# A decoder layer's mixture of experts: dense inside the passes, or 39 gathered tiles behind them

### What does this kernel compute?

```python
x1 = layernorm(x + mamba2(x))             # conv of 4 taps, 2 heads of 128, state 64
x2 = layernorm(x1 + cross_attention(x1, ctx))   # 16 heads of 8
p = softmax(x2 @ router_w.T)              # 8 experts
w, e = top_k(p, 2); w = w / w.sum()
y = sum(w[k] * ((silu(x2 @ w1[e[k]].T) * (x2 @ v1[e[k]].T)) @ w2[e[k]]) for k in (0, 1))   # hidden width 256
out = layernorm(x2 + y)
```

### Which lines change?

The units leave the passes. Each pass stores its x2 to DRAM, and beside the router (for `b - 1`) it ranks the tokens of each expert by matmuls with a triangle and adds them, as one-hot rows, into a table of the sorted order. Behind the last pass the kernel plans 39 tiles of 128 rows, each of one expert; GpSimd gathers the rows of a tile from DRAM by index, TensorE reads the tile's expert into a register and addresses the weights with it, and the rows of the result are scattered to DRAM, one for each token and choice. Then they are read back, weighed, summed and normalised for the four sequences.

```diff
+TILES = 2 * NB * L // P + E - 1        # 39
+XG, XS, YS = 8, 4, 4
 # sync engine
-                store(b - 1)
-                total = sp.to_reg(16 * b)
-                sp.wait_ge(stored, total)
-            store(NB - 1)
+                keep(b - 1)             # res[1] (x2) to x2d
+            keep(NB - 1)
+            for i in range(YS):
+                sp.wait_ge(scattered[i], 16 * len(range(i, TILES, YS)))
...
+            for b in range(NB):
+                sp.dma_start(x2s[:, b, :, :], x2_rows[:, b, :, :]).then_inc(back[b], 16)
+                for k in range(2):
+                    sp.dma_start(y01[:, 2 * b + k, :]..., y_rows[:, k, b, :, :]).then_inc(back[b], 16)
+            for b in range(NB):
+                sp.wait_ge(fin["norm"], NT * (b + 1))
+                sp.dma_start(out[:, b, :, :], last_rows[b][:, :, :]).then_inc(stored, 16)
 # TensorE: units(m, ...) out of every place of front(b, m), and
+            def ranks(m):               # before the transpose of x1
+                pe.matmul(o, tri, mask, start=True, stop=False)
+                pe.matmul(o, all1, cm[:, :].unsqueeze(1).broadcast_to([P, NT, E]), start=False, stop=False)
+                for t in range(1, NT):
+                    mm = pe.matmul(o[:, t:, :], all1, mask[:, 0:NT - t, :], start=False, stop=(t == NT - 1))
+            def table(m):               # behind the queries
+                for i in range(2 * NT):
+                    mm = pe.matmul(Y[:, P:2 * P], ohv[:, i, :], ohl[:, i, :], start=(i == 0), stop=(i == 2 * NT - 1))
...
+            def turn(i):
+                pe.wait_ge(gathered[i % XG], 16 * (i // XG + 1))
+                pe.transpose(XT[i % 2][:, 0:P], xg[:, i % XG, :], ident).then_inc(mo["xT"], 1)
+            def up(i):
+                e = pe.value_load(tle[0:1, i:i + 1], min_val=0, max_val=E - 1)
+                at = bass.ds(e * (FC * P), FC * P)
+                pe.matmul(o, xgH[:, i % XS, :], w1H[:, :, at], start=True, stop=False)
+                pe.matmul(o, xgH[:, i % XS, :], w1L[:, :, at], start=False, stop=False)
+                pe.matmul(o, xgL[:, i % XS, :], w1H[:, :, at], start=False, stop=True).then_inc(mo["ab"], 1)
+            def hidden(i):
+                for f in range(FC):
+                    mm = pe.transpose(HT[i % 2][:, f * P:(f + 1) * P], gh[:, i % 2, f * P:(f + 1) * P], ident)
+            def down(i, e):
+                for f in range(FC):
+                    mm = pe.matmul(YB[i % 2][:, 0:D], gt[:, i % 2, f * P:(f + 1) * P],
+                                   w2f[:, bass.ds(e * (FC * D) + f * D, D)], start=(f == 0), stop=(f == FC - 1))
+            for i in range(TILES + 2):
+                if i + 1 < TILES: turn(i + 1)
+                if i < TILES: chosen.append(up(i))
+                if 1 <= i <= TILES: hidden(i - 1)
+                if i >= 2: down(i - 2, chosen[i - 2])
 # ScalarE, of a tile: copy of x's transpose (high part), tanh, copy of the hidden transpose, copy of the result
 # VectorE, of a pass
+                router_weights(m); places(m); marks(m); table_add(m)   # 8 + 9 small steps, 8 one-hot 128x128, one sum
 # VectorE, of a tile: low part of x, (tanh + 1) * a, that * b
 # VectorE, last
+            for b in range(NB):
+                dve.wait_ge(back[b], 48)
+                for k in range(2):
+                    for t in range(NT):
+                        dve.scalar_tensor_tensor(rows[:, t, :], y01[:, 2 * b + k, t * D:(t + 1) * D],
+                                                 gate_s[:, b, t, k:k + 1],
+                                                 rows[:, t, :] if k else x2s[:, b, t, :], ALU.mult, ALU.add)
+                ... bn_stats, bn_aggr, rstd from GpSimd, four tensor_scalar
 # GpSimd
+            def fetch(i):
+                if i >= XG:
+                    pool.wait_ge(mo["xT"], i - XG + 1)
+                pool.indirect_dma_start(out=xg[:, i % XG, :], in_=x2d[:, :],
+                                        in_offset=bass.IndirectOffsetOnAxis(ap=src[:, i:i + 1], axis=0))
+            def send(i):
+                pool.wait_ge(mo["yo"], i + 1)
+                pool.indirect_dma_start(out=yd[:, :], in_=yo[:, i % YS, :],
+                                        out_offset=bass.IndirectOffsetOnAxis(ap=dst[:, i:i + 1], axis=0),
+                                        bounds_check=2 * TOKENS - 1, oob_is_err=False)
+            for i in range(XG):
+                fetch(i)
+            for i in range(TILES):
+                send(i)
+                if i + XG < TILES:
+                    fetch(i + XG)
```

More of the change, by code:

```diff
@@ L41 @@
 U = E * FC
+TILES = 2 * NB * L // P + E - 1
+XG, XS, YS = 8, 4, 4
+TOKENS = NB * L
+COLS = TOKENS // P
+EMPTY = float(4 * TOKENS)
 EPS = 1e-5
@@ L104, in decoder_kernel @@
         ident = con[:, IDENT:IDENT + P]
+        all1 = con[:, ALL1:ALL1 + P]
+        iota_p = con[:, IOTAP:IOTAP + P]
         tri = con[:, TRI:TRI + P]
@@ L154, in decoder_kernel @@
         topf = sb("topf", [P, NT, 8])
-        stage = sb("stage", [P, 8, L])
-        mt_u, mt_h, ye = stage[:, 0:2, :], stage[:, 2:5, :], stage[:, 5:7, :]
+        gate_s = sb("gate_s", [P, NB, NT, 2])
+        rk = sb("rk", [P, 2, NT, E])
+        rr = sb("rr", [P, 2 * NT])
+        ri = sb("ri", [P, 2, 2 * NT], I32)
+        rf = sb("rf", [P, 2, 2 * NT])
+        cm = sb("cm", [P, E])
+        msum = sb("msum", [P, E])
+        vv = sb("vv", [P, 2 * NT])
+        ohl = sb("ohl", [P, 2 * NT, P])
+        ohv = sb("ohv", [P, 2 * NT, P])
+        tab = sb("tab", [P, P])
+        pl = sb("pl", [P, 8, E + 8])
+        ge = sb("ge", [P, 2, TILES, E])
+        tl = sb("tl", [P, 4, TILES])
+        tle = sb("tle", [P, TILES], I32)
+        pick = sb("pick", [P, TILES])
+        vf = sb("vf", [P, 3, TILES])
+        src = sb("src", [P, TILES], U32)
+        dst = sb("dst", [P, TILES], U32)
+        stage = sb("stage", [P, 8, L])
+        moe = stage[:, :, :].rearrange("p a l -> p (a l)")
+        xg = moe[:, 0:XG * P].rearrange("p (a l) -> p a l", a=XG)
+        yo = moe[:, 1024:1024 + YS * D].rearrange("p (a l) -> p a l", a=YS)
+        gu, gh, gt = (moe[:, 1536 + 512 * k:2048 + 512 * k].rearrange("p (a l) -> p a l", a=2) for k in range(3))
+        xgH, xgL = x1H[:, :].rearrange("p (a l) -> p a l", a=XS), x1L[:, :].rearrange("p (a l) -> p a l", a=XS)
+        y01 = pr[:, :, :, :].rearrange("p a j l -> p (a j) l")
+        last_rows = (*res, x1)
         win = gz[:, :, :].rearrange("p h l -> p (h l)")[:, 0:642]
@@ L195, in decoder_kernel @@
             "cs_p", "cs", "end_p", "end_d", "end_exp", "total", "key_p", "key32", "keyH",
-            "keyS", "key_in", "val_p", "val_in", "zero", "sel", "moeH", "moeL", "moeLv", "half")}
+            "keyS", "key_in", "val_p", "val_in", "zero", "sel", "moeH", "moeL", "moeLv", "half", "plan0")}
+        kept = sem("kept")
+        plan, plan_p = sem("plan"), sem("plan_p")
+        gathered = [sem(f"gathered{i}") for i in range(XG)]
+        scattered = [sem(f"scattered{i}") for i in range(YS)]
+        back = [sem(f"back{i}") for i in range(NB)]
+        mo = {n: sem(f"mo_{n}") for n in ("xT", "xH", "xL", "ab", "tanh", "u", "h", "hT", "hC", "y", "yo")}
+        fin = {n: sem(f"fin_{n}") for n in ("sum", "stat", "mv", "eps", "rstd", "norm")}
         counts = dict(
             proj=5, csb=2, xtT=2, btT=1, gdot=1, upd=2, ydot=2, wout_d=1, x1T=1, qdot=4, tsc=16,
-            mT=1, ksc=HA, pv=4, psum=1, wo_d=1, x2T=1, logit=1, ab=2 * U, w2d=U,
+            mT=1, ksc=HA, pv=4, psum=1, wo_d=1, x2T=1, logit=1, rank_d=1, table_d=1,
             raw_c=3, tap0=3, tanh_c=3, tanh_z=2, ecs_r=2, dd_r=8, dec=2, xtok_r=2, x1h=1, q32_r=4, mt_r=1,
-            prob=HA, x2h=1, x2c_r=1, lexp=1, tanh_m=U, ye_r=E,
+            prob=HA, x2c_r=1, lexp=1,
             conv=9, xs_r=3, gz_r=2, bw_r=6, m_r=2, s_r=6, y1_r=2,
[L208 to L213, removed]
+            res0=1, res1=1, stat0=4, stat1=4, mv0=4, mv1=4,
+            norm0=4, norm1=4, x1l=1, qh_r=2, qc_r=2, qst_r=4, tmax=16, msplit=3,
+            att_r=2, rs_r=2, lgv=23, topv=8, ohv_r=1, tab_r=1,
+            scb_r=1, copies=8, mask_r=2, csd_r=2, yg_r=2, bo_r=1, eps0=1, eps1=1, rstd0=1, rstd1=1, ohl_r=1,
         )
@@ L235, in decoder_kernel @@
         LAST_TAP = (2, 0, 1)
[L238 to L244, removed]
+        PLAN_PICK, PLAN_ALL = 13, 18
         @block.sync
@@ L341, in values_in @@
                 mm.then_inc(su["val_p"], 1)
[L343 to L371, removed]
             def logits(b):
                 reach(pe, "x2c_r", b, 1)
+                reach(pe, "tab_r", b - 1, 1)
                 for t in range(NT):
@@ L545, in front @@
                     values_in()
-                units(m, AT_NORM)
+                else:
+                    ranks(m)
                 reach(pe, "norm0", b, 4)
@@ L557, in front @@
                            x1H[:, :], x1L[:, :], done["qdot"])
-                units(m, AT_QUERY[1:])
+                if m is not None:
+                    table(m)
```

(192 more changed lines are left out.)

224 lines of the change are left out of this document (87 added, 137 removed).

### What does the profiler show before the change?

One profiled execution on the slowest core, in us unless ns is written; L12 is line 12 of the kernel. 1 busy time (PEld: TensorE's weight loads), 2 busy tenths in 40 slices (PEclk: granted clock), 3 DMA queues, 4 the chain that ended last, 5 costly groups with the idle time before them and its releaser, 6 DMA issues.

```text
span 441.1 us, 6402 instructions
## 1 busy us (share of the span) xinstructions
PE 357.7 (81%) x1984; PEld 265.8 (60%) x1984; DVE 288.6 (65%) x654; ACT 200.6 (45%) x467; POOL 103.2 (23%) x124
## 2 busy tenths in 40 slices
PE   3648655998698999994999999967989999399981
PEld 2536543345577778643887777346877774178871
DVE  2852789248878884298877952788788742656552
ACT  4624630478113536675226355782145464024451
POOL 5003161002503212315003212243041213102223
PEclk9656965699699999997899999997999999859998
DMA  8600000000000000010000000100000000000000
GB/s 273 284 12 3 24 0 0 1 0 12 3 0 1 1 1 0 1 59 0 0 0 0 0 0 0 48 12 0 0 0 0 0 0 24 0 2 0 2 0 24
DMA packets 3880, 8.69 MB, mean 20 GB/s; under 512 B 715, under 2 KB 1432, under 8 KB 3480
## 3 DMA queue, kind: packets, MB, share of 16 engines
q1 hardware_dynamic: 3864, 8.49, 5.5%
HBM read 6.92 MB, written 1.05 MB: 18 GB/s over the span
## 4 chain that ended last, share of the span: by engine, by line
PE 50%; DVE 27%; issue 8%; ACT 7%; POOL 4%; DMA 1%; DVEq 1%; POOLq 0%; ACTq 0%; SPq 0%
PE moe_y L369 10%; DVE smax L1075 6%; PE moe L353 5%; PE moe L357 5%; PE moe L354 5%; DVE res L957 3%; PE front L442 3%; DVE acc L962 3%; PE front L525 3%; PE front L511 2%; PE front L443 2%; DVE rsum L1097 2%; PE front L529 2%; PE front L452 2%; DVE qst L1064 2%
## 5 line engine op out<-in xcount | busy, mean ns | idle before, releaser
L669 ACT ACTIVATE stage<-moe 128x512 f32<-128x512 f32 x64 | 38.5, 601 | 75.3 <-PE moe L357 74.0
L1228 POOL TENSOR_TENSOR res<-stage,res 128x512 f32<-128x512 f32 x32 | 40.8, 1276 | 136.0 <-ACT stage L663 136.0
L369 PEld LDWEIGHTS moe_y<-w2s,stage 128*128 128x128 f32 x512 | 65.3, 191 | 12.0 <-ACT stage L663 8.1
L930 DVE SCALAR_TENSOR_TENSOR stage<-stage,moe 128x512 f32<-128x512 f32 x64 | 43.8, 684 | 41.1 <-ACT stage L669 40.4
L369 PE MATMUL moe_y<-w2s,stage 128*128 128x128 f32 x512 | 68.1, 277 | 2.5 <-ACT stage L663 2.5
L353 PE MATMUL moe<-x2H,w1H 128*128 128x512 f32 x128 | 55.8, 436 | 0.8 <-ACT x2H L684 0.7
L663 ACT ACTIVATE stage<-moe_y,lg 128x128 f32<-128x128 f32 x128 | 36.5, 368 | 42.3 <-PE moe_y L369 32.5
L357 PE MATMUL moe<-x2L,w1H 128*128 128x512 f32 x128 | 52.1, 407 | 0.1
L354 PE MATMUL moe<-x2H,w1L 128*128 128x512 f32 x128 | 51.9, 405 | 0.0
L935 DVE TENSOR_TENSOR stage<-stage,moe 128x512 f32<-128x512 f32 x64 | 44.0, 687 | 9.2 <-DVE stage L930 6.3
L706 ACT ACTIVATE pr<-front 77x512 f32<-77x512 f32 x64 | 34.9, 593 | 13.6 <-PE front L443 13.5
(11 more groups left out here) (188 smaller groups left out, 615.3 us busy)
## 6 DMA issues: line engine op xcount, KB each, us to landing
stage<-w SPq DMA_DIRECT2D x1, 1024.0 KB, 6.3
stage<-v SPq DMA_DIRECT2D x1, 1024.0 KB, 8.3
w2s<-w SPq DMA_DIRECT2D x1, 1024.0 KB, 10.3
xt<-x_tok SPq DMA_DIRECT2D x4, 256.0 KB, 3.1
out<-res SPq DMA_DIRECT2D x4, 256.0 KB, 2.5
xf<-x_feat SPq DMA_DIRECT2D x1, 768.0 KB, 5.8
pr<-xs SPq DMA_DIRECT2D x4, 128.0 KB, 2.2
gz<-w_in SPq DMA_DIRECT2D x1, 321.0 KB, 2.9
```

Of the source, the lines that this page charges most:

```text
L369: mm = pe.matmul(Y[:, t * D:(t + 1) * D], mt_h[:, u % 3, t * P:(t + 1) * P], w2s[:, u, :], start=(u % FC == 0 and t == 0), stop=(u % FC == ...
L669: act.activation(mt_u[:, u % 2, :], M[2 * u % 3][:, :], ACT.Tanh).then_inc(done["tanh_m"], 1)
L930: dve.scalar_tensor_tensor(mt_u[:, u % 2, :], mt_u[:, u % 2, :], 1.0, a[:, :], ALU.add, ALU.mult).then_inc(done["moe_u"], 1)
L1228: pool.tensor_tensor(res[2][:, :, :], ye[:, e % 2, :].rearrange("p (t d) -> p t d", t=NT), res[1 if e == 0 else 2][:, :, :], ALU.add).then ...
```

### How long did it take before?

| | us |
|---|---|
| median of 3 runs | 448.63 (443.42 to 449.15) |
| span of the profiled execution | 441.1 |
| TensorE matmul busy | 357.7 (81%) |
| VectorE busy | 288.6 (65%) |
| ScalarE busy | 200.6 (45%) |
| GpSimd busy | 103.2 (23%) |

### What happened to the run time?

Change in run time: +14.2%.

The changed kernel takes 506.16 us (median of 4 runs, 505.4 to 514.47) against 446.02 us (440.42 to 449.15): 1.1418 times the time before, interval 1.1345 to 1.1491. The profiled execution took 505.4 us, its span 503.6 us.

A forecast was written before the change was run, and what follows sets the result against it. It took TensorE to bound the expert tail and a chain through all engines the passes; 342 (last x2 copy) + 18 + 4 + 133 + 10 + 28 + 3 = 538 us of span, plus 7, gave 545 us, range 500 to 595.

The forecast's parts named there:

- Passes would fall to some 79 us and give back 45 us: Three passes: experts there mostly fill idle time, so a pass takes about 79 us, longer router included, giving back 45 us.
- A tile would cost 3.4 us: Gathered tiles behind the last pass: 2.7 us of TensorE plus unpriced register load, gather and scatter; 133 us for 39.
- way to end not slower: Whole kernel: passes without experts take 58 us, tiles 2.7 us, time about 454 us; chances 0.02 faster, 0.03 within 2%.
- The plan, some 45 small steps, would take 18 us: Behind the last x2 copy: router, ranks, one-hot rows, table and plan as small dependent steps, estimated at 18 us.
- Drain, read-back, sums and store, 41 us: After the tiles: drain, scatter and reading back 10 us, sums and norms of four sequences 28 us, store 3 us.
- The first gather: Between the plan and the first tile: fetching the first tile's rows, put at 4 us.
- Seven us between span and time: Whole kernel: the measured time was taken as 7 us more than the summed span of 538 us.

### Why the time came out near the lower end of the forecast of 545 us (500 to 595, slower)

The main cause of the loss is the place of the expert work. Between the steps of the passes, dense experts of three sequences cost 48.1 us, 16 us a sequence, because each pass has a chain through all engines that leaves TensorE idle (without the experts it works for 171.5 of the 223.4 us of three passes). Behind the last pass nothing is left to hide behind: with nothing but the dense units moved there (all of them on the last sequence's rows, as much work as before), the stretch behind the last pass took 166.1 us, against 54.1 us before, and the kernel 492.03 to 513.87 us in four executions. The gathered tiles, 39 of what would be 128 of a tile with an expert in the dense form, took 164.7 us with their plan and their sum, so gathering bought nothing there. The difference to before is 110.6 us behind the passes less 48.1 us in them, 62.5 us of span. That the time ended 39 us below the 545 is mostly the tiles' doing: 33 us. The lesser misses partly cancel.

- *Passes would fall to some 79 us and give back 45 us, because experts mostly filled idle time.* Right: 48.1 us. What the step did not see is that the idle time comes with a price: without the experts the granted clock of TensorE in the passes fell from 0.94-0.97 to 0.71-0.83. With 49 matmuls a pass put into the gaps, which compute nothing, three passes took 214.5 us in place of 223.4 (one trace of each), and the kernel 498.87 us in place of 506.16. In the 28.8 us of the plan, of which TensorE worked 8.8, the granted clock was 0.50, the lower level of 1.2 GHz. The Trainium skill, in "TensorE: Matmul & The Clock Gate" (Part 1: The HAM clock gate), has the throttled state as the default, which activity releases. This trace agrees.
- *A tile would cost 3.4 us: 2.7 us of TensorE, and more for the register load and the DMAs, which were not priced.* This step failed, by 33 us: 39 tiles took 99.6 us, 2.55 each. Both its parts were off. TensorE needs 1.53 us, measured with gathers issued elsewhere and fixed experts, because the mean durations of pipelined matmuls overlap: in the dense tail before, a matmul of 512 columns lasts 0.40 us and the next starts 0.23 us after its start. The count was off the other way: the five instructions of 128 columns show as seven in the trace, as each of a tile's two last products shows as two records (the dense units' 64 products a sequence show as 128), and at the 0.28 and 0.45 us taken from the rows that would have been 3.3 us. And what sets the pace is GpSimd, which issues a gather (0.97 us) and a scatter (1.01 us) for each tile with 0.30 us ahead of each. With the gathers made plain copies from SyncE, of rows in storage order, a tile took 1.85 us and the kernel 481.04 us; without the register load alone the tiles took 2.38 us, against 2.40 with it. The forecast's way to end not slower, at 454 us, asked for tiles at 2.7 us and for passes of 58 us; the first came true, the second did not, and 65 us of the stretch behind the passes are not tiles at all.
- *The plan, some 45 small steps, would take 18 us.* Mis-sized: 26.0 us. The 18 came from no row of the trace. VectorE's small steps took about 0.2 us each; but GpSimd took 4.76 us for eight one-hot blocks, where VectorE took 2.39, and TensorE 3.78 us for the table at half clock, one behind the other.
- *Drain, read-back, sums and store, 41 us.* 36.3 us. The sequences were indeed summed one after the other, 5.85 us each and not 7. The first gather, put at 4 us, took 2.9.
- *Seven us between span and time.* Mis-sized: the profiled execution took 505.4 us with a span of 503.6. The seven was the median of several executions set against the span of one of them; in each execution on record the time lies 1.8 to 2.4 us above its span.

### What carries over to other kernels?

Work that fills gaps is priced by what its removal gives back (16 us a sequence here), not by what it keeps busy; before it is moved to where nothing overlaps it, ask what it will cost there alone (37.5 us a sequence, eight experts of 4.68). A third of the arithmetic was no gain here, where a unit of it brings two indirect DMAs on one engine, at 2.59 us a pair, and a plan and a sum ahead of and behind it; with one of the two taken off that engine the kernel still took 481.04 us. And the cost of a matmul in a dense stream is the distance of two starts (0.23 us here), not its mean duration (0.40 us).

### What did the runs show of the hardware that was not expected?

- An indirect DMA of 128 rows of 512 bytes keeps GpSimd for 0.97 us (gather) or 1.01 us (scatter), and the next one starts 0.30 us later: of the 78 us from 386 to 464 us GpSimd was busy for 59.3 us in 60 of them, and 60 times 0.30 us nearly fill the rest. They land 2.6 and 2.3 us after the issue (medians). The Trainium skill, in "DMA: Bandwidth & Descriptors" (Anatomy of one DMA — SWDGE (gpsimd) path), gives a DMA issued there a fixed cost of about 2.0 us and calls the descriptor generation in it "small, variable". The landing times here are a little above that cost; the 0.97 and 1.01 us on GpSimd are not small beside it, and how much of them is descriptor generation no run here shows.
- Matmuls that nobody reads made the changed kernel faster: 490.91 to 502.05 us in four executions, against 505.4 to 514.47. Where the passes got shorter, the granted clock was 0.90 and 0.87 in place of 0.71 and 0.72.
- A register load on TensorE in front of each tile costs 0.32 us a tile where TensorE sets the pace (1.85 against 1.53 us) and nothing where it does not (2.40 against 2.38), by one trace of each kernel.
